# A GNN layer and a routed FFN in one kernel: product two groups ahead, and a second transposition taken to VectorE and transfers

**Profile.** How to read it: one execution, slowest core, us unless ns; L and a number is a source line. 1 busy time by engine, 2 the same in 40 slices (tenths; PEclk the granted TensorE clock), 3 DMA queues, 4 the chain that set the end, 5 groups by cost and what they waited for, 6 DMA issues and landing times.

```text
span 1007.7 us, 13843 instructions
## 1 busy us (share of the span) xinstructions
PE 919.6 (91%) x4224; PEld 739.7 (73%) x4224; DVE 715.3 (71%) x1603; ACT 414.3 (41%) x697; POOL 364.9 (36%) x705
## 2 busy tenths in 40 slices
PE   4458288999999999989999999999999999999997
PEld 4347166788787787878878777787777888788885
DVE  6867766676967769587686857769676686876644
ACT  3353235353444534436244343434444254353331
POOL 8887745324152241423414243241522414231010
PEclk9578778999999999999999999999999999999999
DMA  6855240143151432505234151331514224132111
GB/s 162 181 149 130 61 113 10 25 109 90 43 133 22 111 77 56 132 4 128 42 92 96 39 131 29 103 91 43 132 22 112 46 86 116 27 81 46 38 42 42
DMA packets 88734, 80.40 MB, mean 80 GB/s; under 512 B 39475, under 2 KB 76339, under 8 KB 83664
## 3 DMA queue, kind: packets, MB, share of 16 engines
q1 hardware_dynamic: 62904, 70.12, 27.3%
q0 software_dynamic: 25760, 9.42, 4.5%
HBM read 55.06 MB, written 25.60 MB: 80 GB/s over the span
## 4 chain that ended last, share of the span: by engine, by line
PE 44%; DVE 23%; SPq 11%; issue 8%; POOL 8%; DMA 5%; ACT 2%; DVEq 0%; POOLq 0%
PE ps L1319 15%; PE ps L1345 12%; SPq L334 11%; PE ps L1372 10%; DMA z_tile<-z_blocks 3%; DVE h_lo L1018 3%; DVE z_blocks L976 3%; DVE zT_lo L982 2%; DVE x_tile L996 2%; DVE st L954 2%; POOL x_tile L428 2%; PE ps L1300 2%; PE ps L1363 2%; DVE hid L1013 2%; PE ps L1396 1%
## 5 line engine op out<-in xcount | busy, mean ns | idle before, releaser
L489 POOL TENSOR_TENSOR sc<-st 125x4 f32<-125x4 f32 x40 | 10.6, 264 | 509.5 <-DVE st L1001 353.3
L1372 PE MATMUL ps<-w_hi,h_hi 128*125 128x512 f32 x320 | 126.3, 395 | 1.1 <-DVE h_lo L1018 1.1
L1372 PE MATMUL ps<-w_lo,h_hi 128*125 128x512 f32 x320 | 126.2, 394 | 0.0
L1372 PE MATMUL ps<-w_hi,h_lo 128*125 128x512 f32 x320 | 125.9, 393 | 0.0
L1007 DVE TENSOR_TENSOR x_tile<-ps,x_tile 125x512 f32<-125x512 f32 x80 | 54.6, 682 | 99.2 <-PE ps L1372 99.2
L515 POOL DMA_INDIRECT u_tile<-edge_sums,row_idx x80 | 103.2, 1290 | 36.3 <-issue 36.3
L651 ACT ACTIVATE xn_tile<-x_tile,sc 125x512 f32<-125x512 f32 x80 | 58.7, 806 | 138.4 <-POOL sc L543 138.4
L1345 PE MATMUL ps<-xT_hi,w_hi 128*128 128x500 f32 x400 | 113.3, 397 | 2.1 <-DVE xT_lo L988 1.4
L1345 PE MATMUL ps<-xT_hi,w_lo 128*128 128x500 f32 x400 | 107.7, 391 | 0.0
L1345 PE MATMUL ps<-xT_lo,w_hi 128*128 128x500 f32 x400 | 107.1, 389 | 0.0
L683 ACT ACTIVATE h_hi<-hid 128x500 fp32r<-128x500 f32 x80 | 48.3, 624 | 127.5 <-DVE hid L1013 127.5
(11 more groups left out here) (208 smaller groups left out, 1785.4 us busy)
## 6 DMA issues: line engine op xcount, KB each, us to landing
z_tile<-z_blocks SPq DMA_DIRECT2D x288, 64.0 KB
x_tile<-in_x SPq DMA_DIRECT2D x20, 896.0 KB
out<-x_tile SPq DMA_DIRECT2D x19, 896.0 KB
edge_sums<-sums SPq DMA_DIRECT2D x4, 672.0 KB
x_tile<-in_x SPq DMA_DIRECT2D x20, 104.0 KB
out<-x_tile SPq DMA_DIRECT2D x19, 104.0 KB
edge_sums<-sums SPq DMA_DIRECT2D x4, 448.0 KB
u_tile<-edge_sums,row_idx POOLq DMA_INDIRECT x80
```

The costliest lines, as they stand in the source:

```text
L1372: op = t.matmul(ps[0:P, BANK[9 + j], :], lhs[:, m, j * P:(j + 1) * P], rhs[:, m, :], start=False, stop=m == MC - 1 and n == 2)
```

**Starting point.**

| | before |
|---|---|
| median of 3 runs (lowest to highest) | 1006.54 us (1004.63 to 1007.6) |
| the profiled execution, its own time and its span | 1009.4 us, 1007.7 us |
| PE busy, PE weight loads busy | 919.6 us (91%), 739.7 us (73%) |
| DVE, ACT, POOL busy | 715.3 (71%), 414.3 (41%), 364.9 us (36%) |
| bytes moved, share of the DMA engines for the queue of SyncE | 80.40 MB, 27.3% |
| first and last start of an `ffn1` matmul | 163.3 us, 985.6 us |

**Task.**

```python
# x: (10000, 512); 2500 edges src -> dst, dst sorted; E = 16 experts, F = 32, 2 shared experts, top 4
def gnn(x, edge_index, W, b):                  # self loops added
    h = x @ W.T + b
    out = segment_sum((dis[row] * dis[col])[:, None] * h[row], col, n)
    return relu(out)
def ffn(x, gate_w, ...):
    combine = renormalised top-4 softmax of x @ gate_w.T
    routed = sum_e combine[:, e] * (gelu(x @ re_w1[e] + re_b1[e]) @ re_w2[e] + re_b2[e])
    shared = mean_j (gelu(x @ se_w1[j] + se_b1[j]) @ se_w2[j] + se_b2[j])
    return routed + shared
x = x + gnn(layernorm(x), ...)
x = x + ffn(layernorm(x), ...)
```

**Modification.**

`gnn` of group g+2 stands between `ffn1` and `ffn2` of group g, in halves, the first ahead of `turn_comb`; it starts with groups 0 and 1 and the z of group 2 done ahead of the first `ffn1`. xn of group 1 and later is transposed like z: `x_turn` on DVE, 16 transfers (`move_x`), `x_high` on ACT, `x_rest` on DVE. Both share one buffer `blocks`, whose layout makes each transfer 32 runs of 2 KB where `move_z` had 128 of 512 bytes. `z_turn` stands ahead of the DVE operation that frees `spread_comb`. There are five x slots, the banks are shared otherwise, and every loop is unrolled.

```diff
-    XS = 4
+    XS = 5
...
-        ACC = [0, 1, 2]
-        BANK = [ACC[i] for i in (0, 1, 2, 0, 1, 2, 0, 1, 2, 0, 1, 2, 1)]
-        TR = [3, 4]
+        FFN1_BANK, GNN_BANK, FFN2_BANK = [0, 1, 2, 3, 4], [0, 1, 2, 3], [4, 0, 1, 2]
         SPREAD = [5, 6]
+        TR = SPREAD
...
# SyncE
+            def move(cols, done):
                 for a in range(4):
                     for q in range(4):
-                        sp.dma_start(z_cols[32 * q:32 * (q + 1), :, a, :, :].rearrange("p c j r -> p c (j r)"),
-                                     z_blocks[32 * a:32 * (a + 1), :, :, :].rearrange("p (c q) j r -> p c q (j r)", q=4)[:, :, q, :]
-                                     ).then_inc(z_moved, 16)
+                        sp.dma_start(cols[32 * q:32 * (q + 1), a, :, :, :].rearrange("p c j r -> p (c j r)"),
+                                     blocks[32 * a:32 * (a + 1), q, :, :, :].rearrange("p c j r -> p (c j r)")).then_inc(done, 16)
-            def body(k, u):
-                move_z(k, u + 2)
-                store(k, u)
-                load(k, u + XS)
+            def body(g):
+                if 1 <= g and g + XS - 1 < G:
+                    load(g + XS - 1)
+                if g + 3 < G:
+                    move_z(g + 3)
+                if g + 2 < G:
+                    move_x(g + 2)
+                if g < G - 1:
+                    store(g)
...
# ScalarE, end of a group
-                if more:
-                    scale2(k, u + 1)
-                    for j in range(J):
-                        xn_hi(k, u + 1, j)
-                if more == 2:
-                    for c in range(KC):
-                        z_high(k, u + 2, c)
+                if g + 1 < G:
+                    x_high(g + 1)
+                if g + 2 < G:
+                    scale2(g + 2)
+                if g + 3 < G:
+                    z_high(g + 3)
...
# VectorE
+            def x_turn(g):
+                after(dve, z_moved, 256 * (min(g + 1, G - 1) - 2))
+                turn(xn_tile, xn_ready, g, x_blocked)
+            def x_rest(g):
+                for i in range(KC + 1):
+                    dve.wait_ge(xT_hi_ok, xT_parts(g - 1) + i + 1)
+                    part, source = column_part(xT_lo, i)
+                    v.tensor_tensor(part, source, f32(column_part(xT_hi, i)[0]), ALU.subtract).then_inc(xT_lo_ok, 1)
...
-                if more == 2:
-                    add_edges(k, u + 2)
+                if g + 3 < G:
+                    add_edges(g + 3)
+                    z_turn(g + 3)
                 dve.wait_ge(h_hi_ok, 6 * g + 2)
                 v.tensor_tensor(h_hi[LOW:CW, MC, :], ps[LOW:CW, SMALL, 0:GN], f32(h_hi[LOW:CW, MC, :]),
                                 ALU.subtract).then_inc(h_lo_ok, 1)
...
-                if more == 2:
-                    z_turn(k, u + 2)
-                residual2(k, u, 0)
-                residual2(k, u, 1)
-                if more:
-                    xn_low(k, u + 1, 0)
-                    xn_low(k, u + 1, 1)
-                residual2(k, u, 2)
-                if more:
-                    xn_low(k, u + 1, 2)
-                    xn_low(k, u + 1, 3)
-                residual2(k, u, 3)
+                residual2(g, 0)
+                if g + 1 < G:
+                    x_rest(g + 1)
+                residual2(g, 1)
+                if g + 2 < G:
+                    x_turn(g + 2)
+                residual2(g, 2)
+                residual2(g, 3)
+                if g + 3 < G:
+                    z_rest(g + 3)
...
# TensorE, between ffn1 and ffn2 of group g
-                turn_comb(k, u)
-                if more and u:
-                    gnn(k, u + 1, 0)
-                spread_comb(k, u, 0)
-                spread_comb(k, u, 1)
-                if more and u:
-                    gnn(k, u + 1, 1)
...
+                if g + 2 < G:
+                    gnn(g + 2, 0, 0)
+                    turn_comb(g)
+                    gnn(g + 2, 0, 1)
+                    gnn(g + 2, 1, 0)
+                    spread_comb(g, 0)
+                    spread_comb(g, 1)
+                    gnn(g + 2, 1, 1)
+                    gnn(g + 2, 2, 0)
+                    spread_comb(g, 2)
+                    spread_comb(g, 3)
+                    gnn(g + 2, 2, 1)
+                    gnn(g + 2, 3, 0)
+                    gnn(g + 2, 3, 1)
```

More of the change, by code:

```diff
@@ L178, in gnn_moe, with by_column, column_part, xT_parts @@
         zT_hi, zT_lo = sb("zT_hi", [128, J, KC, 128], F32R), sb("zT_lo", [128, J, KC, 128], F32R)
-        z_blocks = sb("z_blocks", [128, D // 32, J, 32])
-        z_cols = z_tile[:, :, :].rearrange("p j d -> p (j d)").rearrange("p (c a j r) -> p c a j r", a=4, j=J, r=32)
+        blocks = sb("blocks", [128, 4, KC, J, 32])
         xn_tile = sb("xn_tile", [128, J, D])
         xT_hi, xT_lo = sb("xT_hi", [128, KC, J, P], F32R), sb("xT_lo", [128, KC, J, P], F32R)
+        def by_column(rows):
+            return rows[:, :, :].rearrange("p j d -> p (j d)").rearrange("p (a c j r) -> p a c j r", a=4, j=J, r=32)
+        z_cols, x_cols = by_column(z_tile), by_column(xn_tile)
+        def column_part(tile, i):
+            if i < KC:
+                return tile[:, i, :, 0:96].rearrange("p j (a r) -> p a j r", r=32), x_cols[:, 0:3, i, :, :]
+            return tile[:, :, :, 96:P], x_cols[:, 3, :, :, 0:P - 96]
+        def xT_parts(g):
+            return J + (KC + 1) * g
+        with ExitStack() as before_hid:
+            b2_n = sb("b2_n", [128, D], F32, before_hid)
+            sb2_n = sb("sb2_n", [128, SH, D], F32, before_hid)
+            b2_hi = sb("b2_hi", [128, D], F32R, before_hid)
         hid = sb("hid", [128, MC + 1, GN])
         h_hi, h_lo = sb("h_hi", [128, MC + 1, GN], F32R), sb("h_lo", [128, MC + 1, GN], F32R)
-        b2_n = sb("b2_n", [128, D])
-        sb2_n = sb("sb2_n", [128, SH, D])
-        b2_hi = sb("b2_hi", [128, D], F32R)
         idx_in, bc_in, w_in, w1_in, w2_in = sem("idx_in"), sem("bc_in"), sem("w_in"), sem("w1_in"), sem("w2_in")
@@ L252, in f32 @@
             return ap.bitcast(F32)
[L254 to L273, removed]
         def edge_rows(b):
-            return x_tile[b // J][0:P, b % J, :] if b < XS * J else x_more[0:P, b - XS * J, :]
+            return x_tile[b // J][0:P, b % J, :]
         def low_edge_rows(b):
-            return low_rows[b // J][0:P, b % J, :] if b < XS * J else low_more[0:P, b - XS * J, :]
+            return low_rows[b // J][0:P, b % J, :]
         def same_cols(i, i2):
@@ L348, in first @@
                     sp.wait_ge(e_summed, K * (s + 1))
-                    load(0, s)
+                    load(s)
                 write_sums(NS - 1)
@@ L362, in first @@
                 sp.wait_ge(e_summed, K * NS)
-                load(0, NS - 1)
-            def body(k, u):
-                move_z(k, u + 2)
-                store(k, u)
-                load(k, u + XS)
-            first()
[L371 to L377, removed]
+                load(NS - 1)
+                load(NS)
+                move_x(1)
+            def body(g):
[7 more added lines that the diff above has]
+                    store(g)
+            first()
+            for g in range(G):
+                body(g)
             for j in range(J):
@@ L547, in first, with body @@
                 pool.wait_ge(main_free, 1)
-                rows_for(0, 0)
+                rows_for(0)
                 pool.wait_ge(s_ready, 4)
-                ln1(0, 0)
+                ln1(0)
                 pool.wait_ge(table_in, 64 * NS)
[L552 to L568, removed]
+                fetch(0)
+                rows_for(1)
+                ln1(1)
+                fetch(1)
+                ln2(0)
+                rows_for(2)
+                ln1(2)
+                fetch(2)
+                ln2(1)
+                rows_for(3)
+                fetch(3)
+            def body(g):
+                if g + 3 < G:
+                    ln1(g + 3)
+                if g + 4 < G:
+                    rows_for(g + 4)
+                    fetch(g + 4)
+                if g + 2 < G:
+                    ln2(g + 2)
+            first()
+            for g in range(G):
+                body(g)
         @block.scalar
@@ L700, in first, with body @@
                 for j in range(J):
-                    xn_hi(0, 0, j)
+                    z_hi(1, j)
+                scale2(0)
                 act.wait_ge(b2_ready, 2)
                 sc.activation(b2_hi[0:SH0, :], b2_n[0:SH0, :], ACT.Copy).then_inc(b2_high, 1)
-            def body(k, u, more=2):
-                g, _, _ = steps(k, u)
+                scale1(2)
+                for j in range(J):
+                    z_hi(2, j)
+                for j in range(J):
+                    xn_hi(j)
+                scale2(1)
+            def body(g):
                 act.wait_ge(ffn1_done, 5 * g + 1)
                 after(act, lg_turned, g)
-                sc.activation(logits_f[:, :], ps[:, BANK[0], 0:GN], ACT.Copy).then_inc(act_done, 1)
```

(251 more changed lines are left out.)

243 lines of the change are left out of this document (89 added, 154 removed).

**Effect.** Change in run time: -4.0%.

| | before | after |
|---|---|---|
| median (lowest to highest) | 1006.01 us (1004.63 to 1007.6, 4 runs) | 965.45 us (964.79 to 966.42, 4 runs) |
| ratio to before, 95% interval | | 0.9597 (0.9579 to 0.9615) |
| span of the profiled execution | 1007.7 us | 964.2 us |
| first `ffn1` product of group 0 | 163.3 us | 179.4 us |
| the same of group 19 | 971.8 us | 928.3 us |

The lead-in became 16.1 us longer, the end kept its length, so all was won between the first products of groups 0 and 19: 808.5 us before, 748.9 us after, 59.6 us less. In the two traces that leaves 43.5 us, 3 us more than by the medians, because the profiled execution of the kernel before took 1009.4 us, 3.4 us over its median.

What follows compares the result with a forecast made beforehand. TensorE was taken to bound the pipeline. At most 2.1 us a group won, less a 0.7 us stall, left 25 us in 18 groups: 1006.5 - 25 + 4 + 7 = 992.5, say 992 us, range 972 to 1014.

Steps and rivals of the forecast that it cites:

- TensorE bounds, transposes off it are a gain: In each group, taking 16 transposes of xn off TensorE, the bounding engine, wins 1.5 us.
- TensorE's idle time of 0.65 us a group may go: At the turn of the gate weights, half a product now ahead may remove TensorE's idle 0.65 us per group.
- A stall of 0.7 us a group where DVE frees the spreading: The z transpose ahead of the operation freeing the gate weights' spreading stalls TensorE up to 1.7 us, taken as 0.7.
- somewhat earlier: DVE starts its gate work earlier than in the kernel before, so 0.7 us is taken of a stall up to 1.7.
- 0.41 us as a wait of TensorE that was already there: At the spreading of the gate weights, TensorE already waited 0.41 us in the kernel before.
- Lead-in 7 us of waiting: Before the first FFN product, doing z of group 2 costs an estimated 7 us of waiting.
- last groups 4 us: The last two groups, where it was one, have no product to fill gate waits: an estimated 4 us lost.

Runs made afterwards that it cites:

- each of the two steps alone: Kernel before, loops written out (994.73 us), plus product two groups ahead: 998.97 us; or plus xn by blocks and transfers, product one group ahead: 1289.03 us.

**Why the prediction was wrong.**

**The outcome and its cause.** The kernel became 40.6 us faster (1006.0 to 965.4 us). The main cause is that TensorE, which bounds the pipeline, no longer transposes xn (the normalised input of the FFN): with these transposes alone given back to it, the kernel took 998.97 us, 33.5 us more. The second cause is the loops: with nothing but the loops of the other engines written out, the kernel before took 994.73 us, 11.1 us less than the 1005.8 us measured beside it. The product two groups ahead, the fifth slot, the new banks and the new order of the other engines together cost 4.2 us by themselves (998.97 against 994.73 us). Taken in this order the three steps sum to the 40.4 us between 1005.8 and 965.45 us; in another order the shares may differ, as the kernel after with its loops kept was not run.

**TensorE bounds, transposes off it are a gain: right, but mis-sized.** The forecast took 1.5 us a group, 27 us in 18 groups, from the starts of six transposes in a row. Measured: 1.7 us a group with the transposes given back to TensorE, 1.9 us between the undisturbed groups of the two traces (41.5 and 39.7 us), over 19 groups. The missing parts are the second product behind each run of eight, which starts 0.08 us late, a hold of 0.14 us inside the first run of the kernel before, and the 19th group. The Trainium skill's page "TensorE: Matmul & The Clock Gate", Part 4: PE-mode transpose, gives about 275 ns for a transpose of 128x128 bf16 in one kernel. The records of this trace, of 125x125 f32, come out alike at 277 ns each, but they overlap and start about 0.11 us apart in the runs of eight. The record's length times the count, 4.4 us a group, would have been far off on the other side.

**TensorE's idle time of 0.65 us a group may go: too small, and put down to the wrong place.** It was read from busy time, 640.1 of 650 us. Records of products overlap, so a product that starts 0.2 us late leaves no idle time in that column. By starts, the mean group of the kernel before was 42.55 us and an undisturbed one 41.53: 1.0 us a group. The forecast expected the half product ahead of the turning of the gate's weights to cover this time. But 7.3 of the 9.9 us stood in the three groups where the loops turn back (2.71, 2.62 and 1.93 us), and with nothing but the loops written out TensorE's waits for the gate's weights fell from 9.2 to 0.5 us.

**The loops had no term in the sum.** The forecast did not price the writing out of loops, though the diff does it. DVE stood 2.2 to 2.4 us at each of three loop turns, the gate's weights came late, TensorE idled, and behind two of the three its granted clock fell (to 0.51 over 3.4 us and 0.65 over 3.5 us). It is 11 us of the 40. The Trainium skill's page "Runtime: NRT & Kernel Launch", Instruction fetch mechanics, says that a taken branch to a place outside the instructions held on chip stops the engine for a fetch. The trace agrees in where and how often the engine stood; that it was a fetch, it doesn't show.

**A stall of 0.7 us a group where DVE frees the spreading: this is the step that failed most.** It was to take 13 us; it took nothing. The 2.5 us of z's block transposition do stand ahead of it. But the gate's chain starts earlier. Before, DVE first waited for z's transfers and for ScalarE (38.0 us in 18 waits), and in the group whose rows the forecast read its statistics began 6.2 us behind the first `ffn1` product. With z a group further ahead that row is gone from DVE's waits, they begin 3.2 us behind it, and the gate's work ends 12.7 instead of 14.9 us behind it. Had it still ended at 14.9 us, the same operations would have come some 1.9 us too late for TensorE, an estimate from these rows (14.9 - 12.7 less 0.25 of slack). With the transposes given back to TensorE and all else as after, the gate's work ended at 12.6 to 12.7 us too, so it is the work a group further ahead that moved it. The forecast saw "somewhat earlier" and took 1.0 us for it without a working. It also took 0.41 us as a wait of TensorE that was already there. But its row is one of the weight loads; the row of the products at the same place has no idle mark:

```profile
522.05 0.73 PE L1396 MATMUL ps<-h_hi,expert_of 128*128 128x500 f32 x2
```

By starts the product and its successor lost about 0.2 us there. The room is narrow: about 0.25 us of slack. With one more DVE pass of 0.6 us ahead of the release the kernel took 972.98 us, with three 992.66 us, with TensorE idle there for 0.1 and 1.3 us in each of 17 groups.

**Lead-in 7 us of waiting, last groups 4 us: the waits about right, the lead-in 3.4 us longer.** TensorE's waits for the first z rose from 20.6 to 27.7 us. The lead-in grew by 16.1 us; 5.7 us of that is half a group's product that only moved there, which leaves 10.4 us. Group 18, which has no product to fill it, took 32.2 us where 28.4 would be its work (39.7 less 11.3 of product): 3.8 us.

The steady part won some 58 us (the 59.6 us between the first products of groups 0 and 19, less 5.7 of moved product, and with the 3.8 of group 18 added back), where 25 us had been forecast. The difference of 33 us is made up of 13 us of a stall that wasn't, 8 us of transposes, and what is left, some 11 us, of waits that were not seen. The forecast of 992 us missed by less, 27 us, because the lead-in took 3 us more than forecast and the profiled execution of the kernel before was another 3 us over the time from which the forecast started.

**What to carry to other kernels.**

Where one engine is never idle, take its rate from the starts of like operations in two successive groups, once where nothing disturbs it and once as a mean: the difference is what a schedule can still win, and the busy column hides it. A way round the busy engine that is twice as long (19 us from scaling xn to its last low part here, where the kernel before had 9.4 us from scaling to the next first `ffn1` product) is worth taking only once a group of distance has been bought for it, and each of the two steps alone looked like a mistake here (4 and 294 us slower). When work is put ahead of a wait, size what it does to the slack by the distance from release to use in each group, and not by the releasing engine's share of busy time.

**What the runs showed of the hardware.**

A loop's turn costs an engine 2.2 to 2.4 us here (DVE, bodies of four groups), three times in the run; written out, none is seen. The issue of one block transfer on SyncE's queue takes about 0.65 us and did not fall when its 128 pieces of 512 bytes became 32 of 2 KB: 16 took 10.27 us at 451 us in the kernel before, and in the kernel after

```profile
496.73 10.69 SPq L324 DMA_DIRECT2D xn_tile<-blocks  x16
```

so the two sets of 16 take about 21 of the 39.7 us of a group on SyncE's queue.
